# A graph network's last pass: rows turned by VectorE, sums of a block before its masks

### Which function is being tuned?

```python
h = relu(layernorm(x))
# layers 0 to 2: x = x + (two other products adj @ h, and one with a row term)
support = [(A > 0) @ h, (A < 0) @ h]                     # mask products
edge    = gru_cell(support, h, w_ih_e, w_hh_e, b_ih_e, b_hh_e)
hw      = h @ W_gat
e_plus, e_minus = scores from (A > 0) @ hw, (A < 0) @ hw # leaky_relu(concat @ a)
att     = softmax(where(A > 0, e_plus, where(A < 0, e_minus, NEG_INF)), axis=1)
node    = gru_cell((att * A) @ hw, h, w_ih_n, w_hh_n, b_ih_n, b_hh_n)
x = x + h + diag(adj) * edge + diag(adj) * node
```

### Which lines change?

TensorE no longer turns the block's rows of H3. VectorE transposes four 128x64 tiles in squares of 32x32 into an unused part of `saved`, and ScalarE puts the squares in their places in `hT` by sixteen copies of 32x64, spread between its other steps. Blocks 1 to 6 do the sums of all four units and then all mask products; blocks 0 and 7 keep their order. In blocks 1 to 6 ScalarE makes pairs 8, 11 and 14 of the sixteen, by a sign activation; VectorE makes the others in a new order.

```diff
+ACT_PAIRS = (8, 11, 14)
+        squares = saved[:, 1, IT // 2 * P:]
+        pairs_by_act = [b * UN * UC // 2 + m for b in range(1, NB - 1) for m in ACT_PAIRS]
 # TensorE
             def attended_gates(b):
                 pe.wait_ge(rows_folded, b + 1)
+                if b > 0:
+                    pe.wait_ge(t_ready, b)
...
             def pass2():
                 pe.wait_ge(rows_ready, 2 * NB - 1)
-                for b in range(NB - 1):
+                block_0()
+                for b in range(1, NB - 1):
                     k = b * UN
-                    plain_products(k)
-                    plain_products(k + 1)
-                    mask_products(k)
-                    mask_products(k + 1)
-                    plain_products(k + 2)
-                    if b == 0:
-                        pe.wait_ge(rows_ready, 2 * NB)
-                    plain_products(k + 3)
-                    if b > 0:
-                        pe.wait_ge(t_ready, b)
-                    turn_h3(b, 0)
-                    mask_products(k + 2)
-                    mask_products(k + 3)
+                    for j in range(UN):
+                        plain_products(k + j)
+                    for j in range(UN):
+                        mask_products(k + j)
                     hidden_gates(b)
                     attended_gates(b)
                     gates_above(b)
                 last_block(NB - 1)
...
                 half_products(k + 3, 0)
-                pe.wait_ge(t_ready, b)
-                turn_h3(b, 0)
                 mask_products(k + 2)
 # ScalarE
+            def mask(m):
...
+                nc.scalar.activation(pos[:, at_:at_ + 2, :], ring[:, slot, q:q + 2, :], ACT.Sign).then_inc(masked_by_act, 1)
+            def place_squares(b, lo, hi):
+                act.wait_ge(squares_turned, b + 1)
+                for n in range(lo, hi):
+                    h, c, q = n // 8, n // 4 % 2, n % 4
+                    src = squares[q * S:(q + 1) * S, :].rearrange("p (k h d) -> p h k d", h=2, d=D)
+                    ins = nc.scalar.copy(hT[h * D + c * S:h * D + (c + 1) * S, :, q * S:(q + 1) * S],
+                                         src[:, h, :, c * S:(c + 1) * S])
+                if hi == 16:
+                    ins.then_inc(hT_saved, 1)
...
+                place_squares(0, 0, 16)
+                save_a(0)
+                put_bias(0, G4, IT)
+                save_p(0)
+                for b in range(1, NB):
+                    a1(b - 1, G4, IT)
+                    place_squares(b, 0, 4)
+                    a2(b - 1, U4, IT)
+                    a3(b - 1, IT)
+                    place_squares(b, 4, 10)
+                    a4(b - 1, IT)
                     put_bias(b, G4, IT)
+                    place_squares(b, 10, 16)
                     if b == NB - 1:
...
                         save_half(0)
-                    save_hT(b, 0)
+                    else:
+                        save_a(b)
+                    for m in pairs_by_act:
+                        if m // (UN * UC // 2) == b:
+                            mask(m)
                     save_p(b)
...
-                save_half(1)
                 a4_half(0)
+                save_half(1)
 # VectorE
+            def turn_squares(b):
+                if b > 0:
+                    dve.wait_ge(hT_saved, b)
+                for it in range(IT):
+                    ins = dve.transpose(squares[:, it * D:(it + 1) * D], H3[:, b * IT + it, :])
+                ins.then_inc(squares_turned, 1)
...
+                for b in range(1, NB - 1):
                     t = slice((b - 1) * IT, b * IT)
+                    d1(b - 1, t, G4, IT)
+                    turn_squares(b)
+                    d2(b - 1, t, IT)
+                    masks(b, 4, 6)
+                    d3(b - 1, G4, IT, False)
+                    d4(b - 1, G4, IT)
+                    d5(b - 1, t, IT)
+                    d6(t, IT)
                     fold_rows(b)
-                    masks(b, 14, 19)
+                    masks(b, 6, 18)
                     fold_masks(b)
-                    masks(b, 19, 22)
+                    masks(b, 18, 20)
                 b, t = NB - 1, slice((NB - 2) * IT, (NB - 1) * IT)
                 d1(b - 1, t, G4, IT)
+                turn_squares(b)
                 d2(b - 1, t, IT)
-                masks(b, 6, 8)
+                masks(b, 4, 8)
```

More of the change, by code:

```diff
@@ L23 @@
 D = 64
+S = 32
 IT = 4
@@ L205, in gnn_stack @@
         masked = sem("masked")
+        masked_by_act = sem("masked_by_act")
         sums_a = sem("sums_a")
@@ L227, in gnn_stack @@
         bias_put = sem("bias_put")
+        squares_turned = sem("squares_turned")
         hT_made = sem("hT_made")
@@ L267, in diag_unit, with wait_mask @@
             return b // 2
+        pairs_by_act = [b * UN * UC // 2 + m for b in range(1, NB - 1) for m in ACT_PAIRS]
+        def wait_mask(eng, m):
+            made = sum(n <= m for n in pairs_by_act)
+            if m in pairs_by_act:
+                eng.wait_ge(masked_by_act, made)
+            else:
+                eng.wait_ge(masked, m + 1 - made)
         added = [i for i in range(NB - 1) if blocks[1][i] not in PUT_OFF]
@@ L551, in mask_products @@
                     if q % 2 == 0:
-                        pe.wait_ge(masked, (k * UC + q) // 2 + 1)
+                        wait_mask(pe, (k * UC + q) // 2)
                     ins = pe.matmul(PS[:, ACC_P, :], H3HL[:, u * UC + q, :], pos[:, (k * UC + q) % POS, :],
@@ L578, in pass2, with block_0 @@
                 last_block(NB - 1)
+            def block_0():
+                plain_products(0)
+                plain_products(1)
+                mask_products(0)
+                mask_products(1)
+                plain_products(2)
+                pe.wait_ge(rows_ready, 2 * NB)
+                plain_products(3)
+                mask_products(2)
+                mask_products(3)
+                hidden_gates(0)
+                attended_gates(0)
+                gates_above(0)
             def half_products(k, h):
@@ L732, in save_hT @@
                 nc.scalar.copy(hT[:], PS[:, bank, 0:IT // 2 * P].rearrange("p (k n) -> p k n", n=P)).then_inc(hT_saved, 1)
+            def mask(m):
+                k, q = divmod(2 * m, UC)
+                n = 2 * PER + k
+                _, b, u, slot = uses[n]
+                wait_unit(act, n)
+                if u == diag_unit(b):
+                    act.wait_ge(diag_cleared, b + 1)
+                act.wait_ge(pairs_used, m + 1 - POS // 2)
+                at_ = 2 * m % POS
+                nc.scalar.activation(pos[:, at_:at_ + 2, :], ring[:, slot, q:q + 2, :], ACT.Sign).then_inc(masked_by_act, 1)
[8 more added lines that the diff above has]
+                    ins.then_inc(hT_saved, 1)
             def a1(v, G, n):
@@ L786, in pass2 @@
             def pass2():
[L787 to L794, removed]
+                place_squares(0, 0, 16)
[9 more added lines that the diff above has]
+                    a4(b - 1, IT)
                     put_bias(b, G4, IT)
-                    if 0 < b < NB - 1:
-                        save_a(b)
+                    place_squares(b, 10, 16)
                     if b == NB - 1:
@@ L807, in pass2 @@
                 a3_half(0)
+                a4_half(0)
                 save_half(1)
-                a4_half(0)
                 a3_half(1)
@@ L1164, in masks @@
                     for m in range(b * UN * UC // 2 + lo, min(b * UN * UC // 2 + hi, PER * UC // 2)):
-                        mask(m)
+                        if m not in pairs_by_act:
+                            mask(m)
                 masks(0, 0, 6)
                 tail2(NB - 1)
-                for b in range(NB - 1):
-                    t = slice((b - 1) * IT, b * IT)
[L1171 to L1175, removed]
-                    masks(b, 6, 8)
[L1177 to L1180, removed]
+                dve.drain()
+                turn_squares(0)
+                masks(0, 6, 14)
+                fold_rows(0)
+                masks(0, 14, 19)
+                fold_masks(0)
+                masks(0, 19, 20)
+                for b in range(1, NB - 1):
+                    t = slice((b - 1) * IT, b * IT)
+                    d1(b - 1, t, G4, IT)
[6 more added lines that the diff above has]
+                    d6(t, IT)
                     fold_rows(b)
-                    masks(b, 14, 19)
+                    masks(b, 6, 18)
                     fold_masks(b)
-                    masks(b, 19, 22)
+                    masks(b, 18, 20)
                 b, t = NB - 1, slice((NB - 2) * IT, (NB - 1) * IT)
                 d1(b - 1, t, G4, IT)
+                turn_squares(b)
                 d2(b - 1, t, IT)
-                masks(b, 6, 8)
+                masks(b, 4, 8)
                 d3(b - 1, G4, IT, False)
```

### What did one profiled run look like?

How to read it: one execution, slowest core, us unless ns; L and a number is a source line. 1 busy time by engine, 2 the same in 40 slices (tenths; PEclk the granted TensorE clock), 3 DMA queues, 4 the chain that set the end, 5 groups by cost and what they waited for, 6 DMA issues and landing times.

```text
span 572.4 us, 6802 instructions
## 1 busy us (share of the span) xinstructions
PE 560.0 (98%) x2420; PEld 253.5 (44%) x2420; DVE 398.7 (70%) x797; ACT 223.5 (39%) x353; POOL 17.6 (3%) x47
## 2 busy tenths in 40 slices
PE   7999999999999999999999999999999999999994
PEld 2235434444344443344334433454545555454762
DVE  5699999983669563569884033657776878778776
ACT  5899899400083830439420000023132232313231
POOL 0000000000000000000000000001020101010101
PEclk9999999999999999999999999999999999999998
DMA  8999987989997006999999994097979789898200
GB/s 305 425 371 407 413 332 270 386 339 419 433 425 334 0 1 247 430 428 428 422 365 431 429 427 210 4 347 311 392 314 389 315 311 346 325 379 325 123 1 19
DMA packets 14117, 180.00 MB, mean 314 GB/s; under 512 B 1664, under 2 KB 1792, under 8 KB 3584
## 3 DMA queue, kind: packets, MB, share of 16 engines
q1 hardware_dynamic: 13680, 178.48, 76.8%
q0 software_dynamic: 400, 1.05, 0.5%
HBM read 178.48 MB, written 1.05 MB: 314 GB/s over the span
## 4 chain that ended last, share of the span: by engine, by line
PE 93%; DMA 4%; SPq 1%; DVE 1%; issue 0%; DVEq 0%; ACT 0%; POOL 0%
PE PS L419 34%; PE PS L540 17%; PE PS L482 15%; PE PS L553 10%; PE PS L411 5%; DMA ring<-in_at 4%; PE PS L591 2%; PE PS L435 2%; PE PS L513 2%; PE PS L383 1%; PE PS L520 1%; SPq L301 1%; PE PS L528 1%; PE PS L504 1%; PE PS L370 1%; PE PS L380 0%
## 5 line engine op out<-in xcount | busy, mean ns | idle before, releaser
L419 PE MATMUL PS<-ring,H_buf 128*128 128x512 f32 x448 | 195.3, 595 | 0.0
L924 DVE SCALAR_TENSOR_TENSOR tally<-ring,tally 128x2048 bf16<-128x2048 f32 x56 | 128.4, 2293 | 5.2 <-issue 0.9
L419 PEld LDWEIGHTS PS<-ring,H_buf 128*128 128x128 f32 x448 | 84.3, 190 | 105.5 <-issue 105.3
L705 ACT ACTIVATE pos<-ring 128x2048 fp32r<-128x2048 f32 x64 | 122.3, 1911 | 6.2 <-DMA ring<-in_at 1.3
L540 PE MATMUL PS<-ring,H_buf 128*64 128x512 f32 x448 | 99.4, 596 | 0.5 <-issue 0.5
L1029 DVE TENSOR_SCALAR pos<-ring 128x1024 fp32r<-128x1024 f32 x128 | 80.3, 690 | 6.0 <-issue 3.5
L482 PE MATMUL PS<-ring,H_buf 128*64 128x512 f32 x384 | 84.4, 595 | 0.0
L553 PE MATMUL PS<-pos,H3HL 128*128 128x512 f32 x256 | 63.4, 399 | 0.1
L540 PEld LDWEIGHTS PS<-ring,H_buf 128*64 128x64 f32 x448 | 30.9, 137 | 60.6 <-issue 60.6
L553 PEld LDWEIGHTS PS<-pos,H3HL 128*128 128x128 f32 x256 | 46.8, 188 | 17.4 <-issue 7.4
L482 PEld LDWEIGHTS PS<-ring,H_buf 128*64 128x64 f32 x384 | 26.8, 137 | 52.3 <-issue 52.0
(11 more groups left out here) (142 smaller groups left out, 391.9 us busy)
## 6 DMA issues: line engine op xcount, KB each, us to landing
ring<-in_at SPq DMA_DIRECT2D x82, 2048.0 KB, 11.7
ring<-in_at SPq DMA_DIRECT2D x8, 512.0 KB, 9.1
W<-in_weights SPq DMA_DIRECT2D x1, 1012.0 KB, 20.4
out<-X POOLq DMA_DIRECT2D x7, 128.0 KB, 5.4
X<-in_x SPq DMA_DIRECT2D x2, 256.0 KB, 3.4
X<-in_x SPq DMA_DIRECT2D x1, 512.0 KB, 11.4
T<-in_biases SPq DMA_DIRECT2D x1, 225.0 KB, 22.2
out<-X POOLq DMA_DIRECT2D x2, 64.0 KB, 1.9
```

Of the source, the lines that this page charges most:

```text
L419: ins = pe.matmul(PS[:, bank, :], H_buf[:, u * UC + q, (0, D)[k - 1]:(2 * D, 3 * D)[k - 1]], ring[:, slot, q, :], start=first and q == 0, ...
L705: nc.scalar.activation(pos[:, 0:4, :], ring[:, uses[n][3], h * 4:h * 4 + 4, :], ACT.Sign, accum_out=sgn_col[:, at_ + h:at_ + h + 1]).then_ ...
L924: ins = dve.scalar_tensor_tensor(tally4[:], A, 0.0, tally4[:], ALU.is_gt, ALU.add)
```

### How fast was the old version?

| | |
|---|---|
| Time, median of 3 runs | 574.4 us (572.71 to 574.49) |
| The profiled execution | 574.41 us, span 572.4 us, granted TensorE clock 0.995 |
| Busy: PE, PE weight loads | 560.0 us (98%), 253.5 us (44%) |
| Busy: DVE, ACT, POOL | 398.7 us (70%), 223.5 us (39%), 17.6 us (3%) |
| The chain that ended last | PE 93%, DMA 4%, SPq 1%, DVE 1% |
| Moved from HBM | 178.48 MB, 314 GB/s over the span |

### Did it help?

The kernel now needs 0.98% less time.

| | Before | After |
|---|---|---|
| Time, median of 4 runs each | 574.2 us (572.71 to 574.49) | 568.42 us (567.21 to 568.74) |
| Ratio, 95% interval | | 0.9902 (0.9885 to 0.9919) |
| The profiled execution, span | 574.41 us, 572.4 us | 568.46 us, 566.4 us |
| Busy: PE, DVE, ACT | 560.0, 398.7, 223.5 us | 553.2, 392.6, 270.2 us |

The account below looks back on a forecast made before the run. TensorE was taken to bound the last pass, its matmuls almost without idle time, so only its own stream counts unless a mask comes late: 574.4 - 4.3 - 0.6 + 1.2 = 570.7 us, range 568.6 to 574.2.

Parts of the forecast that it names:

- The turning matmuls: TensorE, each block: removing them saves the 0.54 us from their first start to the next mask matmul; eight blocks, 4.3 us.
- The order of sums and masks: TensorE, blocks 1 to 6: two fewer changes between sums and mask products save perhaps 0.1 us a block, 0.6 us in all.
- The supply of masks: Run of sixteen pairs: six lie ready, VectorE and ScalarE make the others in time; no wait, by 0.2 to 0.9 us.
- The danger named for the other side: Output arithmetic delayed 3 us, pair 6 about 1.5 us late in six blocks: 9 us, 579.7 us; chance of slower 0.09.
- The last block: VectorE makes two more pairs there and turns the rows, so the last pair comes some 1.2 us later: minus 1.2 us.

### Why was the prediction wrong in size and right in direction?

The forecast was 570.7 us with a range down to 568.6 us; the kernel takes 568.42 us. 3.7 us were expected and 5.8 us came. The main cause of the outcome is that TensorE bounds this pass and its stream became shorter by 0.80 us in each of six blocks (25.01 us to 24.21 us), about half from the turning and half from the order. The mechanism was the one forecast; the sizes of its terms were not.

**The turning matmuls, forecast at 8 x 0.54 = 4.3 us: over-sized.** The 0.54 us was the distance from their start to the next mask matmul, and it held 0.1 us of the change from sums to masks, which stays when the turning goes. With VectorE and ScalarE turning the rows and the sums and masks in the old order a block went from 25.01 to 24.62 us, 0.40 us unrounded. Over the pass the turning gave about 3.3 us: 2.38 in blocks 1 to 6, 0.46 in block 0 and 0.44 in block 7 before its loss.

**The order of sums and masks, forecast at "perhaps 0.1 us a block, 0.6 us in all": the step that failed.** It gave 0.41 us a block, 2.4 us; the forecast took two changes between the kinds to cost almost nothing because its rows showed little there. With the new order alone and the turning still on TensorE the kernel took 571.47 us against 573.65 us; with four rounds a block instead of two it took 577.7 us, 0.37 us for each added round. The size could have been read: 16 mask products took 3.85 us, which looked like nothing special, but their own steady step is 0.225 us and 16 of those are 3.6 us. The remaining 0.25 us belongs to the change, and the single starts on both sides of it, all in the trace of before, add up to 0.35 us for going there and back. Small products put among the sums show what is paid for: nothing fixed (0.01 us) with weights of 64 columns, as the sums have, and 0.29 us with weights of 128 columns, all in float32. The turning, with the 64 columns of the sums, has no price but its own length: 0.44 us by the starts, after the 0.1 us of the change, and 0.38 to 0.40 us by whole blocks. The Trainium skill says in "TensorEngine Tiling (Array Packing)", section Key Properties, that changing the tiling mode, not just the tile, drains TensorE. If weights of 64 and of 128 columns are two such modes, the measurements agree with it, 0.29 to 0.41 us for there and back; the page gives no figure, and no row here shows a drain as such.

**The supply of masks, forecast to hold by 0.2 to 0.9 us: right.** In five of the six blocks the run of sixteen pairs took 7.50 to 7.53 us; in the other the weight loads waited once for VectorE, 0.3 us, and it took 7.64 us. The margin was real but narrow, and owed to ScalarE: with its three pairs given back to VectorE the run took 8.62 us, a block 25.29 us, and the kernel 574.61 us against 573.65 us before, the whole gain gone. The danger named for the other side, that ScalarE's small copies and the turning delay the output arithmetic, did not come. The sixteen copies took 0.24 us each in gaps where ScalarE waited anyway; the output arithmetic (VectorE's last steps for the block before) ended at 398.91 us in a block whose sums ended at 400.69 us.

**The last block, forecast to lose 1.2 us by a late mask: over-sized.** It lost 0.23 us (mask run of 4.53 us, before 4.30 us). The forecast added VectorE's two more pairs and the transposes to its chain as if that had been full. It was not. VectorE begins its gate arithmetic 0.30 us after the block's first sums, not 0.99 us, since it makes two pairs after the last fold and not three; the transposes fill a wait for ScalarE; and 0.57 us in which VectorE waited for TensorE before its pairs are gone. So its pairs start 3.06 us into the block, not 4.37 us, which pays for the two more, and in both kernels the next step starts 5.58 us into the block. The last mask even comes 0.20 us earlier in the block (14.19 us, before 14.39 us); it is late because, with the turning gone, the run that wants it starts 0.44 us earlier.

**Left out of the sum: ScalarE's last two steps.** The diff puts the first half's tanh ahead of the second half's copy. The end of the kernel, where the chain runs through ScalarE and VectorE, became 0.3 us shorter (7.94 to 7.60 us from the last four products to the end). With only these two put back it was 7.9 us again, and up to the issue of the last write, which leaves out the varying length of that write, every run of the old order took 4.8 us and every run of the new one 4.5 us.

In sum: 3.3 + 2.4 - 0.2 + 0.3 = 5.8 us. Against the forecast of 3.7 us the order brought 1.8 us more, the last block 1.0 us more and the end 0.3 us more, and the turning 1.0 us less; that this last error had the other sign is luck, and it kept the forecast as near as it was. The spans differ by 6.0 us; the other 0.2 us lie ahead of the last pass, which this change leaves as it was, and its starts differed by up to 1.7 us between single runs here.

### What carries over to other kernels?

Where TensorE bounds a stage and shows no idle time, set the length of each run of matmuls against its count times its own steady step: what is left over is the price of the changes between shapes of weights, and it goes when products of one shape are put together. Count what the buffers must hold before doing so: a longer run needs its inputs at TensorE's pace, and here that took a second engine. An operation that stands at such a border is worth less than its distance to the next row, and one on a full engine is best moved into the waits of others, even if they need sixteen instructions for four.

### What did the runs show of the hardware?

A change of the weights' shape costs TensorE time that its matmul rows do not show as idle: 0.29 us for 64 columns to 128 and back with float32 on both sides, 0.35 to 0.41 us between the sums and the float32r mask products. The weight loads show where it lies. Within a run the next load starts with the matmul before its own. At the change to the masks it starts only with its own matmul (394.50 us), after 0.81 us without a load where 0.28 us is usual, and two steps are longer: 0.53 us for 0.43, then 0.33 us for 0.225. Small float32 products among the sums did the same with 128 columns (0.81 us without a load) and not with 64 (0.29 us). Why the load does not run ahead there, no row shows.

With all masks on VectorE and late, a pair of mask matmuls started every 0.60 us, and its second followed the first by 0.34 us (405.078 to 405.417 us), as at a change of shape, not by 0.225 us. There too the load starts with its own matmul, at 405.08 us, after waiting 0.30 us for VectorE. That suggests that the longer second step comes with any load that could not run ahead; it was not tested by itself.

"VectorE: DVE Perf Modes" in the Trainium skill, section The three transpose paths, says that VectorE transposes only squares of 32x32, and that agrees: four 128x64 tiles took 0.62 us together, but the squares then had to be put in place, here by 16 copies of 0.24 us on ScalarE, 3.9 us a block, all to take 0.40 us a block off TensorE. It paid because TensorE was the full engine and ScalarE was not.
